# Recommender tower: one more table looked up by matching, ids spread by TensorE, dense features moved into spare rows of layer 1

**Profiler page.** The page is one execution under the profiler, slowest core; times in us unless marked ns, Lnnn a source line. Parts: engine busy times, 40 slices in busy tenths (PEclk is TensorE's granted clock), DMA queues, the critical chain, the costliest instruction groups (busy, mean ns, idle before and its releaser), DMA issues.

```text
span 112.2 us, 2508 instructions
## 1 busy us (share of the span) xinstructions
PE 95.2 (85%) x1020; PEld 83.2 (74%) x1020; DVE 67.0 (60%) x106; ACT 60.0 (53%) x107; POOL 72.9 (65%) x92
## 2 busy tenths in 40 slices
PE   4964979789797989779999997976996999897992
PEld 4952767567585867659999997964995987896980
DVE  4489989999999999901292274202049423268111
ACT  0529158999697798735786162346338240154120
POOL 2777777776777677767776777777777773036000
DMA  2699999999992689312221222112221121000000
GB/s 43 204 268 313 265 267 261 253 240 248 259 216 77 248 321 300 95 48 53 69 57 47 53 61 56 47 47 57 66 51 48 54 63 47 6 0 0 6 0 1
DMA packets 7933, 13.50 MB, mean 120 GB/s; under 512 B 3337, under 2 KB 4361, under 8 KB 7794
## 3 DMA queue, kind: packets, MB, share of 16 engines
q1 hardware_dynamic: 5618, 8.62, 28.7%
q0 software_dynamic: 2304, 4.72, 16.3%
HBM read 13.34 MB, written 0.00 MB: 119 GB/s over the span
## 4 chain that ended last, share of the span: by engine, by line
PE 56%; DVE 23%; ACT 9%; DMA 5%; issue 3%; SPq 1%; ACTq 0%
PE acc L548 18%; PE wide L576 13%; DVE mask L418 12%; PE acc L621 10%; DMA raw<-tbl_in 5%; DVE pairsT L476 4%; PE bank L556 4%; ACT embT L322 4%; PE bank L643 3%; ACT hi L317 3%; DVE pairsT L470 3%; PE acc L589 2%; PE acc L605 2%; DVE folded L464 2%; PE bank L633 2%
## 5 line engine op out<-in xcount | busy, mean ns | idle before, releaser
L299 POOL DMA_INDIRECT rows<-tbl_in,idx x72 | 69.2, 961 | 23.2 <-issue 21.7
L418 DVE TENSOR_TENSOR mask<-idsb,wide 125x2048 fp32r<-125x2048 int32 (+1 forms) x16 | 31.6, 2015 | 2.1 <-DMA idsb<-ids_row_in 2.0
L548 PE MATMUL acc<-mask,hi 125*128 125x512 f32 x64 | 24.7, 401 | 6.1 <-DVE mask L418 3.8
L548 PE MATMUL acc<-mask,lo 125*128 125x512 f32 x64 | 24.2, 393 | 1.0 <-DVE lo L428 1.0
L322 ACT ACTIVATE embT<-bank 128x512 f32<-128x512 f32 (+2 forms) x19 | 18.3, 1010 | 8.7 <-PE bank L556 8.7
L548 PEld LDWEIGHTS acc<-mask,hi 125*128 125x128 f32 x64 | 11.9, 188 | 10.3 <-issue 6.3
L576 PE MATMUL wide<-embT 128*64 128x54 f32 x512 | 16.2, 223 | 0.9 <-ACT embT L366 0.9
L576 PEld LDWEIGHTS wide<-embT 128*64 128x64 f32 x512 | 15.4, 138 | 1.7 <-issue 1.3
L464 DVE COPY_PREDICATED folded<-other,wide 128x208 f32<-128x208 int32 x16 | 6.0, 389 | 15.5 <-ACT folded L377 14.9
L548 PEld LDWEIGHTS acc<-mask,lo 125*128 125x128 f32 x64 | 11.9, 188 | 3.7 <-DVE lo L428 1.4
L621 PE MATMUL acc<-pairsT,w_sb 128*128 128x128 f32 x96 | 11.4, 277 | 1.9 <-DVE pairsT L476 1.9
(11 more groups left out here) (47 smaller groups left out, 83.8 us busy)
## 6 DMA issues: line engine op xcount, KB each, us to landing
raw<-tbl_in SPq DMA_DIRECT2D x8, 448.0 KB
idsb<-ids_row_in SPq DMA_DIRECT2D x8, 256.0 KB, 8.3
rows<-tbl_in,idx POOLq DMA_INDIRECT x72, 3.5
w_sb<-w1p_in SPq DMA_DIRECT2D x1, 1024.0 KB
w_sb<-W_top_in SPq DMA_DIRECT2D x1, 512.0 KB
raw<-tbl_in SPq DMA_DIRECT2D x8, 52.0 KB
dense_sb<-r_dense_features_in SPq DMA_DIRECT2D x1, 256.0 KB, 7.7
w1a<-W_top_in SPq DMA_DIRECT2D x1, 256.0 KB, 2.8
```

The source lines that it names most:

```text
L299: pool.indirect_dma_start(out=rows[:, t, n, :], out_offset=None, in_=tables[f], in_offset=bass.IndirectOffsetOnAxis(ap=idx[:, t, f:f + 1], ...
L418: nc.vector.tensor_tensor(mask[:, part[0]:part[-1] + 1, :], idsb[0:TP, m, :][:, None, :].to_broadcast(shape), row_ps[:, part[0]:part[-1] + ...
L548: last = nc.tensor.matmul(dst, part[t % 2][:, r * D:(r + 1) * D], mask[:, r, :], start=(n == 0), stop=(n == len(order) - 1))
```

**Timings so far.**

| what | before |
|---|---|
| measured time, median of 3 | 114.28 us |
| profiled execution, its own time | 114.0 us |
| its span | 112.2 us |
| TensorE busy | 95.2 us (85%) |
| VectorE busy | 67.0 us (60%) |
| ScalarE busy | 60.0 us (53%) |
| GpSimd busy | 72.9 us (65%) |

**Computes.**

```python
B, F, D = 512, 26, 128
e = stack([tbl_f[ids[:, f]] for f in range(26)], axis=1)   # (512, 26, 128)
sd = einsum('bfd,bd->bf', e, dense)                        # each field with the dense vector
ss = einsum('bfd,bgd->bfg', e, e)                          # each field with each field
pairs = ss[:, iu, ju]                                      # upper triangle, 325 values
z = concatenate([dense, sd, pairs, dense], axis=1)         # (512, 607)
h = maximum(z @ W_top1 + b_top1, 0)                        # (512, 512)
h = maximum(h @ W_top2 + b_top2, 0)                        # (512, 256)
y = h @ W_top3                                             # (512, 1)
```

**Modification.** The ids of the matched fields came as one DMA a field that copied 2 KB to 128 partitions; now all nine id rows are loaded once, and TensorE spreads one row over the partitions with a matmul against a 0/1 matrix, twice, into two banks of `wide` (`spread`), from which VectorE and ScalarE read. Field 10 is matched and no longer gathered: 9 matched, 17 gathered fields. The dense features come already transposed by DMA. Their product with `w1d` (the sum of the first and last 128 rows of W_top1) had matmuls of its own ("layer1 dense"); now the dense features are loaded into rows of `pairsT` that held no pair, and the rows of `w1d` are copied by 15 DMAs into the same rows of `w1_sb`, so that the matmuls of layer 1 include them. `pairsT` now has a buffer for each tile, the loop order of the evacuation of gathered fields is turned, and the order of steps is another. Waits follow these changes.

```diff
-MATCHED = [0, 4, 7, 8, 16, 18, 19, 22]
+MATCHED = [0, 4, 7, 8, 10, 16, 18, 19, 22]
...
-LAST_ROWS = SLOTS * (MERGED - 4 * (KC - 1))
-GROUP_STARTS = [[0, 4, 8, 12, 16, NG]] * (TILES - 1) + [[0, 4, 8, 12, 16, 17, NG]]
+SPARE_ROWS = SLOTS - NV
+DENSE_FIRST = SLOTS * (MERGED % 4)
+DENSE_PLACES = [(KC - 1, DENSE_FIRST, P - DENSE_FIRST)]
+DENSE_PLACES += [(k // 4, SLOTS * (k % 4) + NV, SPARE_ROWS) for k in range(MERGED)]
+GROUP_STARTS = [[0, 4, 8, 12, 15, NG]] * (TILES - 1) + [[0, 4, 8, 12, 15, 16, NG]]
...
-FILLS = 34
+FIRST_FILLS, FILLS = 8, 26
...
-LAST_DVE_MOVES = [QUADRANTS[:6], QUADRANTS[:7]]
-LAST_ACT_MOVES = [QUADRANTS[6:8], QUADRANTS[7:11]]
-LAST_POOL_MOVES = [QUADRANTS[8:], QUADRANTS[11:]]
+LAST_DVE_MOVES = [QUADRANTS[:6], QUADRANTS[:6]]
+LAST_ACT_MOVES = [QUADRANTS[6:9], QUADRANTS[6:11]]
+LAST_POOL_MOVES = [QUADRANTS[9:], QUADRANTS[11:]]
...
+def dense_places():
+
+    out, first = [], 0
+    for chunk, row, count in DENSE_PLACES:
+        count = min(count, D - first)
+        if count:
+            out.append((chunk, row, first, count))
+        first += count
+    assert first == D
+    return out
...
-        idsb = sb("idsb", [P, NM, B], i32)
+        ids_matched = sb("ids_matched", [NM, B], i32)
+        ids_r = sb("ids_r", [NM, B], f32r)
+        pick = sb("pick", [NM, NM, P], f32r)
...
-        dense_sb = sb("dense_sb", [P, TILES, D])
...
-        pairsT = [sb(f"pairsT{i}", [P, KC, 4, NJ]) for i in range(2)]
+        pairsT = sb("pairsT", [P, TILES, KC, 4, NJ])
...
-        row_ps = wide[0:TP, 0, QJ * PAIR_COLS:QJ * PAIR_COLS + ROWS]
...
-        early = [("fields", t, g) for t in range(2) for g in range(len(GROUPS[t]))][:8]
+        early = [("fields", t, g) for t in range(2) for g in range(len(GROUPS[t]))]
         steps = []
         for m in range(NM):
 
-            take = 0 if m == 0 else 2 if m == 5 else 1
-            steps += [("match", m, 0)] + ([("dense", 0, 0)] if m == 1 else []) + early[:take]
+            take = 0 if m == 0 else 2 if m in (4, 8) else 1
+            steps += [("match", m, 0)] + ([("base", 0, 0)] if m == 2 else []) + early[:take]
             early = early[take:]
         assert not early
         steps += [
-            ("gram", 0, 0), ("fields", 1, 3), ("fields", 1, 4), ("gram", 0, 1), ("layer1 dense", 0, 0),
-            ("layer1 dense", 0, 1), ("gram", 1, 0), ("fields", 2, 0), ("layer1", 0, 0), ("layer1", 0, 1),
-            ("gram", 1, 1), ("layer2", 0, 0), ("layer2", 0, 1), ("layer1 dense", 1, 0), ("layer1 dense", 1, 1),
-            ("layer1", 1, 0), ("layer1", 1, 1), ("fields", 2, 1), ("layer3", 0, 0), ("layer2", 1, 0),
-            ("layer2", 1, 1), ("fields", 2, 2), ("fields", 2, 3), ("layer3", 1, 0), ("fields", 2, 4),
-            ("layer1 dense", 2, 0), ("layer1 dense", 2, 1), ("gram", 2, 0), ("gram", 2, 1), ("fields", 3, 0),
-            ("fields", 3, 1), ("layer1", 2, 0), ("layer1", 2, 1), ("fields", 3, 2), ("layer2", 2, 0),
-            ("layer2", 2, 1), ("layer1 dense", 3, 0), ("layer1 dense", 3, 1), ("fields", 3, 3), ("layer3", 2, 0),
-            ("fields", 3, 4), ("fields", 3, 5), ("gram", 3, 0), ("gram", 3, 1), ("layer1", 3, 0), ("layer1", 3, 1), ("layer2", 3, 0),
-            ("layer2", 3, 1), ("layer3", 3, 0)]
-        BANK = ("dense", "fields", "layer2", "layer3")
+            ("gram", 0, 0), ("gram", 0, 1), ("gram", 1, 0), ("gram", 1, 1), ("fields", 2, 0), ("fields", 2, 1),
+            ("layer1", 0, 0), ("fields", 2, 2), ("layer1", 0, 1), ("fields", 2, 3), ("layer2", 0, 0), ("layer2", 0, 1),
+            ("fields", 2, 4), ("layer1", 1, 0), ("layer1", 1, 1), ("layer3", 0, 0), ("gram", 2, 0), ("gram", 2, 1),
+            ("layer2", 1, 0), ("layer2", 1, 1), ("layer1", 2, 0), ("layer1", 2, 1), ("fields", 3, 0), ("fields", 3, 1),
+            ("layer3", 1, 0), ("fields", 3, 2), ("layer2", 2, 0), ("layer2", 2, 1), ("fields", 3, 3), ("fields", 3, 4),
+            ("fields", 3, 5), ("gram", 3, 0), ("gram", 3, 1), ("layer3", 2, 0), ("layer1", 3, 0), ("layer1", 3, 1),
+            ("layer2", 3, 0), ("layer2", 3, 1), ("layer3", 3, 0)]
+        BANK = ("fields", "layer2", "layer3")
...
-            dst = embT[:, t * P:(t + 1) * P, G0 + group[0]:G0 + group[0] + len(group)].rearrange("p b f -> p f b")
-            return dst, bank[:, n, 0:len(group) * P].rearrange("p (f b) -> p f b", b=P)
+            dst = embT[:, t * P:(t + 1) * P, G0 + group[0]:G0 + group[0] + len(group)]
+            return dst, bank[:, n, 0:len(group) * P].rearrange("p (f b) -> p b f", b=P)
...
-            dst = pairsT[t % 2][SLOTS * x:SLOTS * (x + 1), 0:KX[x], s, cols]
-            return dst, folded[t % 2][SLOTS * s:SLOTS * (s + 1), x:x + 4 * KX[x] - 3:4, s % PAIR, cols]
+            dst = pairsT[SLOTS * x:SLOTS * x + NV, t, 0:KX[x], s, cols]
+            return dst, folded[t % 2][SLOTS * s:SLOTS * s + NV, x:x + 4 * KX[x] - 3:4, s % PAIR, cols]
...
+            sp.dma_start(ids_matched[:, :], ids_row).then_inc(ids_matched_in, 16)
             for m, f in enumerate(MATCHED):
 
-                def ids_of_all():
-                    sp.dma_start(idsb[:, m, :], ids_row[m:m + 1, :].to_broadcast([P, B])).then_inc(idsb_in[m], 16)
-
-                if m != 1:
-                    ids_of_all()
                 if m >= RAWS:
 
                     sp.wait_ge(hi_ready, m - RAWS + 1)
@@ -262,17 +275,25 @@
                 full = TP // 16 * 16
                 sp.dma_start(raw[0:full, m % RAWS, :], table[0:full, :]).then_inc(raw_in[m % RAWS], 16)
                 sp.dma_start(raw[full:TP, m % RAWS, :], table[full:TP, :]).then_inc(raw_in[m % RAWS], 16)
+                if m == NM - 3:
+                    sp.dma_start(w1a[:, :], w1[0:D, :]).then_inc(w1_in, 16)
+                    sp.dma_start(w1b[:, :], w1[D + F + F * (F - 1) // 2:, :]).then_inc(w1_in, 16)
                 if m == 1:
-                    ids_of_all()
-                if m == 1:
-                    sp.dma_start(dense_sb[:, :, :], dense.rearrange("(t p) d -> p t d", p=P)).then_inc(dense_in, 16)
+                    sp.dma_start(denseT[:, :], dense_cols).then_inc(dense_in, 16)
                     with nc.allow_non_contiguous_dma(reason="a small mask laid on partitions"):
                         sp.dma_start(other[:, :], other_rows).then_inc(other_in, 16)
-            sp.wait_ge(hi_ready, NM - 1)
-            sp.dma_start(w1a[:, :], w1[0:D, :]).then_inc(w1_in, 16)
-            sp.dma_start(w1b[:, :], w1[D + F + F * (F - 1) // 2:, :]).then_inc(w1_in, 16)
-            sp.dma_start(w1_sb[:, :, :], w1p.rearrange("p (k n) -> p k n", k=KC)).then_inc(w_in, 16)
+            sp.dma_start(w1_sb[:, :, :], w1p.rearrange("p (k n) -> p k n", k=KC)).then_inc(w1p_in, 16)
             sp.dma_start(w2_sb[:, :, :], w2.rearrange("(k p) n -> p k n", p=P)).then_inc(w_in, 16)
+            for x in range(4):
+                first, last = SLOTS * x + NV, SLOTS * (x + 1)
+                sp.dma_start(pairsT[first:last, :, 0:KX[x], :, :].rearrange("p t k s j -> p t (k s j)"),
+                             dense_rows[first:last, :, 0:KX[x] * P]).then_inc(dense_placed, 16)
+            sp.dma_start(pairsT[DENSE_FIRST:P, :, KC - 1, :, :].rearrange("p t s j -> p t (s j)"),
+                         dense_rows[DENSE_FIRST:P, :, (KC - 1) * P:KC * P]).then_inc(dense_placed, 16)
+            sp.wait_ge(w1d_ready, 1)
+            sp.wait_ge(w1p_in, 16)
+            for chunk, row, first, count in dense_places():
+                sp.dma_start(w1_sb[row:row + count, chunk, :], w1d[first:first + count, :]).then_inc(w1d_placed, 16)
...
-                act.wait_ge(idsb_in[m], 16)
+                act.wait_ge(ids_spread, m + 1)
                 if m:
 
                     act.wait_ge(act_mask_ready, m)
-                nc.scalar.activation(distance[:, :], idsb[0:TP, m, :], ACT.Abs,
+                nc.scalar.activation(distance[:, :], wide[0:TP, 2 * (m % 2) + 1, :], ACT.Abs,
...
+            act.wait_ge(ident_ready, 1)
+            nc.scalar.activation(pick[:, :, :], ident[0:NM, 0:NM][:, :, None].to_broadcast([NM, NM, P]),
+                                 ACT.Copy).then_inc(pick_ready, 1)
             act.wait_ge(row_no_ready, 1)
-            act.wait_ge(first_bank_clear, 1)
-            nc.scalar.activation(row_ps, row_no[:, :], ACT.Copy).then_inc(row_ps_ready, 1)
...
-                if kind == "dense":
-                    src = bank[:, bank_no(step) % 2, :]
-                    wait_bank_full(act, step)
-                    nc.scalar.activation(denseT[:, :].rearrange("p (g v j) -> p g v j", j=NJ, v=PAIR), by_column(src),
-                                         ACT.Copy)
-                    move_bank(step, embT[:, :, 0], src)
+                if kind == "base":
+                    act.wait_ge(dense_in, 16)
+                    nc.scalar.activation(embT[:, :, 0], denseT[:, :], ACT.Copy).then_inc(base_moved, 1)
...
-                dve.wait_ge(idsb_in[m], 16)
+                dve.wait_ge(ids_spread, m + 1)
                 for part in parts:
                     if m:
```

(128 more changed lines are left out.)

**Outcome.** Run time went down by 3.4%.

| what | before | after |
|---|---|---|
| measured, median of 4 each | 114.31 us (113.95 to 114.45) | 111.16 us (110.05 to 112.97) |
| ratio, 95% interval | | 0.9661 (0.9605 to 0.9716) |
| profiled execution, its own time | 114.0 us | 110.05 us |
| its span | 112.2 us | 108.2 us |
| TensorE busy | 95.2 us (85%) | 97.5 us (90%) |

A forecast was written before the change was run, and what follows sets the result against it. Bound: GpSimd's gathers and matching plus TensorE's backlog, meeting at tile 3's gram. Both end nearly together, that gram starts 4 to 5 us earlier and the tail stays: -4.4 us, 109.9 us, 8 in 10 between 108.3 and 112.2.

The forecast's parts named there:

- two streams: GpSimd's gathers, and matching followed by TensorE's gram and layers, ending nearly together; tile 3's gram starts 4 to 5 us earlier.
- Gathers: GpSimd's gathers ahead of tile 3's gram: four fewer at 1.25 us each, so the last transposes start at 90.8, not 95.82.
- Matching: Phase up to tile 0's gram, with VectorE full at about 5.0 us a field: ends near 54 instead of 50.4 us.
- The added field: One more field matched on VectorE before tile 0's gram: 5.0 us longer.
- the addition of w1d among the masks: The w1d sum now stands among VectorE's masks before tile 0's gram: 0.6 us longer.
- The gain at the start: Masks no longer wait for id broadcasts, and the first table has 256 KB less ahead of it: about -1 to -2 us.
- Backlog: TensorE's gram and layers between matching and tile 3's gram: 36 to 38 us of work and waits.
- the dense matmuls: TensorE's separate products for the dense features, gone before tile 3's gram: about 1 us a tile, 3 us saved.
- two groups of transposes: Two groups of early transposes that TensorE loses behind matching: 0.8 us saved.
- idle time: Part of TensorE's waiting behind matching goes away; no size of its own, only within the estimate of 36 to 38 us.
- Tail: From tile 3's gram to the end, some 15 us of fold, placing and layers: stays as it was.
- The other side: Longer matching not paid back, through w1d row copies delaying tile 0's layer 1 or slower PSUM masks: 115 us; slower 0.07.

**Why the prediction was right.**

**What bounds the kernel.** The prediction named two streams that meet at tile 3's gram (the product of each sample's vectors, for the last 128 samples): GpSimd's gathers, and TensorE's matching and, behind it, its backlog of grams and layers. That is what the runs show, and it is the main cause of the outcome: the change shortened both streams by about 4 us (last gather 4.38 us earlier, tile 3's gram 3.84 us earlier), and one without the other brought next to nothing or a loss. With field 10 gathered again and all else of the change kept the kernel took 0.992 of the time before, and TensorE waited 6.6 us for rows. With field 10 matched and all else of the kernel before kept it took 1.037, and the last rows lay there for 9.7 us.

**Gathers, forecast 4 x 1.25 = 5.0 us earlier.** Measured 4.38 us. The pace was 1.25 us again; each kernel has one long gather (1.71 us before, 1.77 after), and after there is a second of 1.55 us in place of 0.95, which is the 0.6 us.

**Matching, forecast to end near 54 instead of 50.4 us.** Tile 0's gram, the first step behind it, moved by 4.5 us (50.65 to 55.16), not 3.6. The added field (5.0 us) and the addition of w1d among the masks (0.6 us) were right. The gain at the start was 1.1 us and not up to 2: the second field's masks started at 11.94 instead of 12.40 us, and a wait of 0.6 us for a table fell away. The first table came in time (its high part was ready at 7.57 us), but the first matching matmuls started only at 9.07, behind 26 transposes that keep TensorE busy. The ids by TensorE pay for themselves here: with the broadcast DMAs back in the changed kernel tile 0's gram came 2.2 us later, some 1.9 us of it because TensorE, idle for 2.5 us ahead of the first table, did its first matching step at the lower clock.

**Backlog, forecast 36 to 38 us.** It took 37.9 us from tile 0's to tile 3's gram, 8.35 less than before. The number is right; the make-up behind it was not, and that the sum came out is in part luck. (The forecast adds 54 and 36 to 38 to 90.5 to 92.5; it is 90 to 92.) It took out 3 us for the dense matmuls, 0.8 us for two groups of transposes, and the rest, 3.6 to 5.6 of 45.4 us, as idle time, without saying which wait would go. In single trials on the changed kernel the dense matmuls are worth 1.7 us, since 1.0 of their 2.7 us falls in idle time. The turned loop of the evacuation (the copy of transposed rows out of PSUM) is worth 1.6 us (0.61 us for four fields in place of 1.04); it was in the diff and had no term in the prediction. The new order of steps is the largest, 5.0 us. With the 0.8 us of transposes these sum to 9.1 us, where 8.35 were measured: each was tried alone, and they overlap.

How the order earns its 5.0 us is seen in TensorE's busy time from tile 0's to tile 3's gram (stretch, length, busy us of TensorE, weight loads, VectorE, ScalarE, GpSimd, clock, DMA share, GB/s), before, after, and after with the old order:

```profile
50.65:96.91 46.26, 42.08 (x630) 38.76 (x632) 17.93 (x57) 21.34 (x50) 32.97 (x35) 1.00 0.21 53
```
```profile
55.16:93.07 37.91, 34.79 (x578) 32.81 (x580) 16.72 (x56) 16.74 (x49) 26.23 (x28) 1.00 0.22 53
```
```profile
57.26:100.18 42.92, 36.39 (x582) 33.15 (x584) 17.28 (x57) 16.94 (x49) 24.44 (x26) 1.00 0.18 44
```

Before it was idle for 4.2 us, after for 3.1, and with the old order for 6.5. So the kernel after is shorter by work that is gone (7.3 us) and not by less idle time (1.1 us). Some of that work filled waits: the dense matmuls, and 12 matmuls (1.5 us) that only kept TensorE busy ahead of layer 1 of tile 2 and that the change drops. Without them the old order leaves the time as waits for placing (three, 5.2 us; one of 1.7 us with the new order). The new order turns it into a shorter stretch. How the 7.3 us divide among the pieces of work stays open.

The Trainium skill (SBUF — State Buffer, section Door 1: The DMA port swizzle) states that SBUF has lines of 16 bytes and that each access that goes to a new line is penalised. The trace agrees in direction: evacuations by ScalarE that write 32 words apart took 1.04 us, those that write four words side by side 0.61 us (VectorE 1.05 and 0.69), with PSUM read at a step in the second; no run here separates the cause.

**Tail, forecast unchanged.** It was: 15.29 before against 15.13 us after, from tile 3's gram to the end of the span.

**The other side.** The prediction's strongest way to a slower kernel was that VectorE's masks take longer with ids in PSUM or that the row copies of w1d hold back layer 1. Masks from PSUM are no slower (2016 against 2015 ns), and TensorE entered layer 1 of tile 0 at 63.69 us without a wait for the copies (fourteen, issued from 46.5 to 56.3 us). But the feared outcome was near in another form: the changed kernel with the old order of steps measured 1.013 of the time before.

Sum: -4.4 us forecast, -4.0 us in the traces (each the fastest execution of its kernel), -3.9 us by the ratio (0.034 x 114.3), -3.15 us by the bare medians (109.9 us forecast, 111.16 measured).

**What to carry to other kernels.**

Before moving work from one stream to another, measure how much slack the receiving one has: here a field moved from GpSimd to VectorE and TensorE cost 3.7% alone, and gained 3.4% only with relief on the receiving side. Work that is taken out shortens a stream only where it did not fill a wait: here it took a new order of steps (5.0 of the 8.35 us) for the saved work to show. Put work that waits for another engine's result behind work that is ready, and look in the list of waits for the same releaser named several times. Look also at which index of an evacuation runs innermost in its output; here turning it was worth 1.6 us and two lines.

**What the runs showed of the hardware.**

**TensorE's first work runs at half the pace, and for how long differs from run to run.** The instructions on the tile `ident` (fills, that is transposes that only keep TensorE busy), us 8 to 10, in the kernel after and in the one with the old loop order, which does the same up to there (ns min/median/max):

```profile
L549 PE MATMUL bank<-ident x8: 272/277/421, 7.7 to 8.8; 128*128 128x128 f32 x8
```
```profile
L549 PE MATMUL bank<-ident x8: 421/421/421, 7.8 to 9.3; 128*128 128x128 f32 x8
```

The slow ones follow each other at 0.22 us (eighteen in 4.03 us), fast ones of the same shape at 0.11 (six in 0.67 us ahead of tile 3's gram). The column of the granted clock shows 1.00 (2.4 GHz) in both. In the kernel before the fast pace (272 ns) is there from 5.8 us on. Since in the kernel after the 26 fills stand ahead of the first matching matmuls in the chain, a slow one starts matching at 9.70 instead of 9.07 us and ends the first step at 13.80 instead of 12.75. In the changed kernel with the old order of steps the ids also landed 1.1 us later (VectorE waited 4.1 us for them instead of 3.0). That is why kernels with the same code up to tile 0's gram differ there by 1 to 2 us, and why stretches were compared. The Trainium skill (TensorE: Matmul & The Clock Gate, section What's actually happening) has an array that starts cold at half rate; the durations agree, the clock column does not.

**The granted clock fell to 1.2 GHz behind pauses of 2.5 to 2.9 us.** With ids by DMA TensorE was idle from 7.0 to 9.49 us, waiting for the first table, and then ran its first matching step at half clock. Stretches of 1 us of that run (length, busy time of TensorE, weight loads, VectorE, ScalarE, GpSimd, then granted clock, DMA share, GB/s):

```profile
9.00:10.00 1.00, 0.51 (x2) 0.46 (x3) 1.00 (x1) 1.00 (x2) 0.70 (x2) 0.92 0.99 263
10.00:11.00 1.00, 1.00 (x4) 0.81 (x3) 1.00 (x2) 0.97 (x3) 0.69 (x2) 0.50 1.05 345
11.00:12.00 1.00, 1.00 (x4) 0.71 (x4) 0.85 (x2) 1.00 (x2) 1.00 (x1) 0.50 1.12 308
12.00:13.00 1.00, 1.00 (x4) 0.81 (x3) 0.93 (x1) 0.28 (x1) 0.69 (x2) 0.50 1.12 256
```

Twelve matmuls took 4.63 us there, sixteen took 3.67 us in the kernel after, whose spreads and fills leave no such pause. The run of the kernel before with field 10 matched shows the same (0.50 from 12 to 14 us, behind a wait of 2.85 us), and so does the changed kernel with field 10 gathered again, later: it waited 2.55 us for rows and ran from 67.0 to 69.5 us at 0.50; its chain of waits runs through the gathers all that time, so no cost of it shows. In the profiled execution of the kernel before TensorE paused for shorter times (1.45 and 0.97 us from 7 to 11 us) and the clock stayed at 1.00; seven of the 13 executions of that kernel beside the first group of runs show a mean of 0.985, so the fall comes in some executions only.
